# A graph layer on one core: pair copies on ScalarE, moments behind the scans, overflow blocks shared by three tiles

## Chip, cores, metric

One core of a Trainium2 chip runs the kernel. The metric is the device time in microseconds. Before the change it was 1137.12 us, the median of 3 runs (1136.21 to 1140.66).

## What is computed

The reference is one layer of a graph network with a mixer and a mixture of experts, on 3125 nodes with 256 features and 50000 edges:

```python
xn = layernorm(x)
gathered = edge_weight[:, None] * xn[dst]
support = segment_sum(gathered, src, num_segments=3125)
gnn = relu(support @ weight)
mix = linear_attention(xn) @ wo + bo        # 8 heads, feature map elu + 1
x = x + gnn + mix
x = x + moe(layernorm(x))                   # 8 experts, top 2, 256 -> 512 -> 256, exact gelu
```

The part that the change touches is `support @ weight`: for each edge, row `dst` of a table is added, times a weight, into row `src`. The edges come sorted by `dst`, so `src` is in no order, and the kernel must sort them itself.

## The kernel before

**Layout.** The 3125 nodes are 25 tiles of 125 (T = 125, NT = 25). The edges lie as 128 partitions of J = 391, cut into NW = 17 windows of COLS = 23 columns, 2944 edges each. In a window the edges of one tile of `src` (some 118) are to fill one block of 128 slots; what exceeds 128 goes to an overflow block of the tile. So a tile has C = 18 blocks, 17 of windows and one of overflow, and there are NB = 450.

**First stage, the sort (to some 238 us).** VectorE makes moments of x (L1053: `moments`, first for LN_SPLIT = 5 tiles, then for 20, which wait for a second load of x), tile numbers of all edges, the masks edge-in-tile (L1079), the second moments, running counts per tile (25 scans, L1084), six field values per edge (L1088 to L1096: row, two parts of the column number, three bf16 parts of the weight), and from TensorE's counts the overflow starts (L1100 to L1103). Then comes a loop over windows. Its order is written out in `front()` (L100) as positions on a common axis; every engine walks the same sorted list and does its own part of each entry, in order:

- `prefix w` in two halves (positions 10w and 10w+2): TensorE multiplies counts and masks into prefix ranks (L840 to L846); VectorE reduces them (L1111, L1113) and makes the slot keys (L1118 to L1120). TensorE may be one window ahead of VectorE.
- `hot w` (10w+4): VectorE compares 31 keys per partition with the lane numbers (L1126).
- `field w` (10w+4): VectorE multiplies mask and values, six instructions of 600 elements (L1135).
- `place w` (10w+15): TensorE sums 31 products of hot lanes and fields (L856, L859); ScalarE copies the result out (L752).
- `xturn t` and `gee t` (-30+4.5t and -27+4.5t): for a tile of x ScalarE normalizes (L732), TensorE transposes (L869), ScalarE copies (L742), TensorE multiplies with the GNN weight (L879), ScalarE copies the result (L748), and SP stores it in the DRAM table (L575). For the first five tiles the normalization comes ahead of the list.

After the last tile SP writes the zeros of `extra` (L579) and waits for them before its first loads of the second stage. VectorE makes `slot_col`, `slot_row` and `slot_w` out of the places (L1159 to L1162) and releases `slots_set`.

**Second stage (to the end).** `stages()` (L130) is a list of the same kind. Position x is the sum over block x: POOL gathers 128 rows of the table by an indirect DMA into a ring of RING = 12 buffers (L690), TensorE multiplies them with a one-hot matrix (L899), and POOL waits for block x-12 to be consumed. Between the blocks stand the projections of query, key and value (every third block up to position 78), attention, routing per pair of tiles with four indirect stores by POOL (`send`, L699), and 56 expert blocks of 128 rows, each with two layers on TensorE and an adding indirect DMA by POOL (`give`, L709). The aggregate of tile t is taken by VectorE in `keep` at 18(t+1); SP loads its operands two tiles ahead, and loads w2l (L595) after the first two.

Of the kernel before, what the change touches and what calls it, by code (L numbers as in the profile page):

```python
# [18 lines left out]
ALU = mybir.AluOpType  # L19
# [14 lines left out]
SPILL = 8  # L34
LN_SPLIT = 5
# [4 lines left out]
NB = NT * C  # L40
HEADS, HD = 8, 32
# [7 lines left out]
RING = 12  # L49
# [44 lines left out]

def update_of(k):
# [120 lines left out]
def build(nc, x, src, dst, edge_weight, w_gnn, wq, bq, wk, bk, wv, bv, wo, bo, gamma, beta, Wr, br,  # L216
          W1, b1, W2, b2, out):
    ctx = ExitStack()
    with ctx:
# [36 lines left out]
        slot_col = sb("slot_col", [P, NT, C], I32)  # L256

# [21 lines left out]
        over_w = sb("over_w", [P, J], F32, early)  # L279
# [3 lines left out]
        with ExitStack() as placing:  # L283
# [7 lines left out]
            zeros = sb("zeros", [P, 800], F32, placing)  # L291
            src_i = sb("src_i", [P, J], I32, placing)
            tile_i = sb("tile_i", [P, J], I32, placing)
            tile_f = sb("tile_f", [P, J], F32, placing)
            rest = sb("rest", [P, J], F32, placing)
# [5 lines left out]
            below = sb("below", [P, P], F32, placing)  # L301
# [3 lines left out]
            seen = sb("seen", [P, NT, J], BF16, placing)  # L305
            spilled = sb("spilled", [P, NW, NT], F32, placing)
            spill_at = sb("spill_at", [P, NW, NT], F32, placing)
            spill_b = sb("spill_b", [P, NW, NT], BF16, placing)
# [6 lines left out]
            flag = sb("flag", [P, NW, COLS + SPILL], F32, placing)  # L315
# [11 lines left out]

        rows = sb("rows", [P, RING, D])
        onehot = sb("onehot", [P, 2, PART, T])
# [51 lines left out]
        end_at = sb("end_at", [1, NE], I32)  # L381
# [48 lines left out]
        g_stored = [sem(f"g_stored{i}") for i in range(2)]  # L430
        (mask_set, seen_set, spill_set, counted, prefix_mm, half_ranked, hot_set, field_set, placed, place_taken) = map(sem, (
# [5 lines left out]
        slots_set = sem("slots_set")  # L437
# [121 lines left out]
        def _(sp):  # L559
# [96 lines left out]
        def _(pool):  # L656
# [27 lines left out]
            for name, p, q in plan:  # L684
                if name == "sum":
                    x_ = p
                    if x_ >= RING:
                        pool.wait_ge(block_added, x_ - RING + 1)
                        apart(pool, pool_passed)
                    pool.indirect_dma_start(rows[:, x_ % RING, :], None, table,  # L690
                                            bass.IndirectOffsetOnAxis(ap=slot_col[:, x_ // C, x_ % C:x_ % C + 1], axis=0))\
                        .then_inc(row_in[x_ % RING], 16)
# [22 lines left out]
        def _(act):  # L715
# [20 lines left out]
            for name, i, half in front_plan:  # L736
# [6 lines left out]
                if name == "gee":  # L743
# [4 lines left out]
                    act.activation(g_out[0:T, t % 2, :], g_p[0:T, :], ACT.Copy).then_inc(g_copied, 1)  # L748
                if name == "place":
# [75 lines left out]
        def _(pe):  # L825
# [62 lines left out]
            for name, p, q in plan:  # L888
                n = tiles_of(p) if p < PAIRS else 0
                if name == "sum":  # L890
# [7 lines left out]
                    pe.wait_ge(row_in[x_ % RING], 16 * (x_ // RING + 1))  # L898
                    pe.matmul(agg[t % 2][0:T, :], onehot[:, (i * parts_of(0) + part) % 2, x_ % PER_PAIR % PART, :], rows[:, x_ % RING, :],  # L899
# [128 lines left out]
        def _(dve):  # L1028
# [52 lines left out]
            moments(LN_SPLIT, NT, 1)  # L1081
# [14 lines left out]
            s(dve.tensor_tensor(vals[:, 5, 0:J], rest[:, :], vals[:, 4, 0:J], ALU.subtract))  # L1096
# [3 lines left out]
            s(dve.tensor_scalar(spilled[:, :, :], count_w.rearrange("p (w t) -> p w t", w=NW), -float(P), 0.0, ALU.add, ALU.max))  # L1100
            for w in range(1, NW):
                s(dve.tensor_tensor(spill_at[:, w, :], spill_at[:, w - 1, :], spilled[:, w - 1, :], ALU.add))
            dve.tensor_scalar(spill_b[:, :, :], spill_at[:, :, :], float(2 * P), None, ALU.min).then_inc(spill_set, 1)  # L1103

            for name, i, half in front_plan:
# [15 lines left out]
                if name == "hot":  # L1121
                    w = i
                    n = COLS + SPILL
                    if w >= 2:
                        dve.wait_ge(placed, w - 1)
                    dve.tensor_tensor(hot_lane[:, w % 2, :, 0:n], lane_of[:, :, 0:n], key[:, w, 0:n].unsqueeze(1).to_broadcast([P, P, n]),  # L1126
                                      ALU.is_equal).then_inc(hot_set, 1)
                if name == "field":
                    w = i
                    lo, n = w * COLS, COLS  # L1130
                    if w >= 2:
                        dve.wait_ge(placed, w - 1)
                    n = COLS + 1
# [7 lines left out]
            dve.wait_ge(bias_split, 1)  # L1141
            dve.tensor_tensor(bias_rows[P // 4:, :], bias_in[P // 4:, :], bias_rows[P // 4:, :].bitcast(F32), ALU.subtract).then_inc(bias_split, 1)
# [16 lines left out]
            dve.scalar_tensor_tensor(slot_col[:, :, :], by_slot(1), float(P // 2), by_slot(2), ALU.mult, ALU.add)  # L1159
            dve.tensor_copy(slot_row[:, :, :], by_slot(0))  # L1160
# [247 lines left out]
```

## Time and profile before

| | us |
|---|---|
| median of 3 runs | 1137.12 |
| profiled execution | 1139.93 |
| its span, first to last instruction | 1138.0 |
| VectorE busy | 666.4 (59%) |
| TensorE busy | 857.4 (75%) |
| POOL busy | 621.7 (55%) |
| ScalarE busy | 235.5 (21%) |
| mean granted TensorE clock | 0.837 |
| first gather starts, last gather starts | 239.4, 993.0 |

Busy times are averages over stages with different limits: VectorE's share is high in the sort, POOL's in the second stage. The time from the last gather to the end, 145 us, is expert blocks. A wait is put down to the instruction that ended it.

### The profile page before, as it was taken

To read this page: it belongs to the slowest core of one execution; us is meant where nothing else is said; L and a number is where in the kernel's file an instruction comes from. 1 tells how busy PE (TensorE), PEld (TensorE's weight loads), DVE (VectorE), ACT (ScalarE), POOL (GpSimd) and SP (SyncE) were. 2 spreads that over 40 slices of the span, in tenths; PEclk is the share of its full clock that TensorE was granted. 3 is DMA by queue.
4 is the path that set the end of the run, shared out by engine and by line. 5 is a ranking of instruction groups with operands and counts; after the bars stand their busy time and mean duration, and the time that the engine had idled before them with its cause. 6 is when DMAs were issued, how large, how long until landed. Compare 5 with 4: busy or idle time off the path is not lost.

```text
span 1138.0 us, 14896 instructions
## 1 busy us (share of the span) xinstructions
PE 857.4 (75%) x4316; PEld 658.0 (58%) x4316; DVE 666.4 (59%) x1845; ACT 235.5 (21%) x550; POOL 621.7 (55%) x571
## 2 busy tenths in 40 slices
PE   1227766449998577978887788887978887878995
PEld 1115555439997355856665556565756565656774
DVE  6598999946776586565536455464545455552221
ACT  1003310004543120012212111120201121212442
POOL 0000000047777666767777777777777777741332
PEclk9658987769999767579889879697978889878998
DMA  5201121056556733444445444444444454433232
GB/s 157 71 9 33 33 78 54 1 168 194 136 133 165 268 93 97 110 125 118 128 114 131 111 132 117 125 115 124 105 109 123 117 126 114 121 74 72 47 57 33
DMA packets 81313, 120.56 MB, mean 106 GB/s; under 512 B 16593, under 2 KB 62272, under 8 KB 81236
## 3 DMA queue, kind: packets, MB, share of 16 engines
q0 software_dynamic: 36064, 72.86, 26.6%
q1 hardware_dynamic: 40164, 40.53, 11.9%
q10 hardware_dynamic: 5008, 6.22, 1.8%
q8 instruction: 39, 0.64, 0.2%
q14 instruction: 38, 0.31, 0.1%
HBM read 90.96 MB, written 28.55 MB: 105 GB/s over the span
## 4 chain that ended last, share of the span: by engine, by line
PE 38%; DVE 19%; DMA 18%; issue 12%; POOL 10%; ACT 2%; ACTq 1%; SPq 1%; POOLq 1%; DVEq 0%
PE bank L899 11%; DMA rows<-table,slot_col 7%; POOL rows L690 7%; DMA out<-y,x_blk 5%; DVE fields L1135 4%; PE bank L912 4%; DMA x_in<-in_x 3%; POOL out L709 3%; DVE hot_lane L1126 2%; PE bank L909 2%; DVE seen L1084 2%; PE bank L1000 2%; DMA x<-base 2%; PE bank L1009 1%; PE bank L1021 1%
## 5 line engine op out<-in xcount | busy, mean ns | idle before, releaser
L690 POOL DMA_INDIRECT rows<-table,slot_col x450 | 463.0, 1029 | 386.5 <-DVEq L1173 236.1
L899 PE MATMUL bank<-rows,onehot 128*125 128x256 f32 x900 | 304.2, 447 | 89.1 <-DMA rows<-table,slot_col 88.7
L899 PEld LDWEIGHTS bank<-rows,onehot 128*125 128x125 f32 x900 | 172.4, 217 | 138.8 <-DMA rows<-table,slot_col 97.0
L709 POOL DMA_INDIRECT out<-y,x_blk x56 | 91.7, 1638 | 101.3 <-DMA out<-y,x_blk 55.4
L1383 DVE TENSOR_TENSOR h_l<-bank,h_h 128x512 fp32r<-128x512 f32 x56 | 38.7, 691 | 128.7 <-ACT h_h L816 128.6
L699 POOL DMA_INDIRECT routed<-z,to_row x50 | 64.5, 1290 | 23.0 <-issue 21.5
L1188 DVE TENSOR_TENSOR onehot<-lane_row,slot_row 128x750 f32<-128x750 f32 x75 | 70.3, 937 | 8.4 <-PE bank L899 5.3
L1021 PE MATMUL bank<-w2h,h_h 128*128 x224 | 72.4, 323 | 0.0
L1190 DVE TENSOR_TENSOR onehot<-onehot,slot_w 128x750 f32<-128x750 f32 x75 | 70.6, 941 | 2.6
L1135 DVE TENSOR_TENSOR fields<-mask,vals 128x600 bf16<-128x600 bf16 x102 | 70.8, 763 | 0.0
L856 PE MATMUL bank<-fields,hot_lane 128*128 128x150 bf16 x391 | 43.7, 286 | 33.4 <-issue 33.4
L1380 DVE TENSOR_TENSOR x_l<-bank,x_h 128x256 fp32r<-128x256 f32 x56 | 23.3, 417 | 75.3 <-ACT x_h L806 75.3
L1022 PE MATMUL bank<-w2l,h_h 128*128 x224 | 66.4, 296 | 0.0
L1023 PE MATMUL bank<-w2h,h_l 128*128 x224 | 66.3, 296 | 0.0
L856 PEld LDWEIGHTS bank<-fields,hot_lane 128*128 128x128 bf16 x391 | 40.8, 150 | 35.9 <-issue 35.6
L811 ACT ACTIVATE h<-bank 128x512 f32<-128x512 f32 x56 | 33.4, 597 | 131.2 <-PE bank L1002 131.2
L821 ACT ACTIVATE y<-bank,x_blk 128x256 f32<-128x256 f32 x56 | 26.5, 474 | 152.2 <-PE bank L1023 152.2
L1000 PE MATMUL bank<-w1h,x_h 128*128 x112 | 56.0, 500 | 0.0
L879 PE MATMUL bank<-wg_s,xn_all 128*125 128x256 f32 x100 | 35.1, 484 | 20.2 <-ACT xn_all L742 20.2
L1021 PEld LDWEIGHTS bank<-w2h,h_h 128*128 128x128 f32 x224 | 45.4, 202 | 7.6 <-issue 0.9
L1001 PE MATMUL bank<-w1l,x_h 128*128 x112 | 49.4, 441 | 0.0
L1002 PE MATMUL bank<-w1h,x_l 128*128 x112 | 49.3, 441 | 0.0
(243 smaller groups left out, 1512.9 us busy)
## 6 DMA issues: line engine op xcount, KB each, us to landing
x_blk<-routed SPq DMA_DIRECT2D x56, 129.0 KB, 2.8
rows<-table,slot_col POOLq DMA_INDIRECT x450, 3.0
w2l<-in_L_ffn_W SPq DMA_DIRECT2D x8, 512.0 KB, 10.7
w1l<-in_L_ffn_W ACTq DMA_DIRECT2D x8, 512.0 KB
table<-g_out SPq DMA_DIRECT2D x25, 125.0 KB
extra<-zeros SPq DMA_DIRECT2D x8, 390.6 KB
x_keep<-in_x SPq DMA_DIRECT2D x25, 125.0 KB
extra_in<-extra SPq DMA_DIRECT2D x25, 125.0 KB
```

The source lines that it names most:

```text
L690: pool.indirect_dma_start(rows[:, x_ % RING, :], None, table, bass.IndirectOffsetOnAxis(ap=slot_col[:, x_ // C, x_ % C:x_ % C + 1], axis=0))\
L699: pool.indirect_dma_start(routed, bass.IndirectOffsetOnAxis(ap=to_row[0:T, p % 2, b, k:k + 1], axis=0), z[0:T, p % 2, b, k, :], None).then ...
L709: pool.indirect_dma_start(out, bass.IndirectOffsetOnAxis(ap=x_blk[:, k % XBUF, D + 1:ROW].bitcast(I32), axis=0), y[:, k % YBUF, :], None, ...
L856: pe.matmul(place_p[w % 2].rearrange("p (f t) -> p f t", f=FIELDS), hot_lane[:, w % 2, :, j], fields[:, w % 2, :, j // 2, :, j % 2], start ...
L899: pe.matmul(agg[t % 2][0:T, :], onehot[:, (i * parts_of(0) + part) % 2, x_ % PER_PAIR % PART, :], rows[:, x_ % RING, :], start=c == 0, sto ...
L1000: pe.matmul(h_p, x_h[:, k % 2, c, :], high, start=False, stop=False)
L1021: pe.matmul(y_p, h_h[:, c, :], high, start=False, stop=False)
L1022: pe.matmul(y_p, h_h[:, c, :], low, start=False, stop=False)
L1023: m = pe.matmul(y_p, h_l[:, c, :], high, start=False, stop=c == HC - 1)
L1135: m = dve.tensor_tensor(fields[:, w % 2, f, :, :, :], mask[:, :, lo:lo + n].rearrange("p t (a u) -> p a t u", u=2), vals[:, f, lo:lo + n]. ...
L1188: s(dve.tensor_tensor(now, iota_row[:, :].unsqueeze(1).to_broadcast([P, hi - lo, T]), row_of.unsqueeze(2).to_broadcast([P, hi - lo, T]), A ...
L1190: dve.tensor_tensor(now, now, w_of.unsqueeze(2).to_broadcast([P, hi - lo, T]), ALU.mult).then_inc(onehot_set, 1)
```

## The change

- The multiply of a window becomes one instruction of 3600 elements. It reads two new buffers of pairs, `mask_pair` and `vals_pair`, both single. ScalarE fills them by seven copies of 600 elements per window, a new entry `spread w` at position 10w-5, which waits for `field w-1`.
- The second moments move from ahead of the scans to behind the overflow starts.
- `xturn t` and `gee t` move to -40+4t for t < 5 and 8+6.4(t-5) for the others, `gee` 3 behind.
- Three tiles share an overflow block. Their starts are running sums over the tiles; `spill_col` is the sum of the three column numbers. POOL gathers it once per group, into one of two own buffers: 25 x 17 + 9 = 434 gathers. The ring has 10 rows. TensorE still does 450 block products.
- The zeros are written from a buffer of 200 numbers per partition, read four times, in place of 800.
- `flag` is bf16; `over_w`, `below` and `end_at` become aliases of other buffers; the bias subtraction moves into the window loop.

```diff
+SHARE = 3
-RING = 12
+RING = 10
+        at.append((10 * w - 5, 4, "spread", w, 0))
     for t in range(NT):
-        at.append((-30 + 4.5 * t, 5, "xturn", t, 0))
-        at.append((-27 + 4.5 * t, 6, "gee", t, 0))
+        x_ = -40 + 4 * t if t < LN_SPLIT else 8 + 6.4 * (t - LN_SPLIT)
+        at.append((x_, 5, "xturn", t, 0))
+        at.append((x_ + 3, 6, "gee", t, 0))
...
+            mask_pair = sb("mask_pair", [P, (COLS + 1) // 2, NT, 2], BF16, placing)
+            vals_pair = sb("vals_pair", [P, FIELDS, (COLS + 1) // 2, NT, 2], BF16, placing)
...
-                sp.dma_start(extra.rearrange("(p a) n -> p (a n)", p=T)[:, k * w:(k + 1) * w], zeros[0:T, 0:w]).then_inc(zeros_out, 16)
+                sp.dma_start(extra.rearrange("(p a) n -> p (a n)", p=T)[:, k * w:(k + 1) * w].rearrange("p (r n) -> p r n", r=4), zeros[0:T, :].unsqueeze(1).to_broadcast([T, 4, w // 4])).then_inc(zeros_out, 16)
...
                 if name == "sum":
+                    t, c = divmod(p, C)
+                    r = t * NW + c
+                    if c < NW:
+                        if r >= RING:
+                            pool.wait_ge(block_added, sum_of(r - RING) + 1)
+                            apart(pool, pool_passed)
+                        pool.indirect_dma_start(rows[:, r % RING, :], None, table,
+                                                bass.IndirectOffsetOnAxis(ap=slot_col[:, t, c:c + 1], axis=0)).then_inc(row_in[r % RING], 16)
+                    elif t % SHARE == 0:
+                        g = t // SHARE
+                        if g >= 2:
+                            pool.wait_ge(block_added, (g - 1) * SHARE * C)
+                            apart(pool, pool_passed)
+                        pool.indirect_dma_start(spill_rows[:, g % 2, :], None, table,
+                                                bass.IndirectOffsetOnAxis(ap=spill_col[:, g:g + 1], axis=0)).then_inc(spill_in[g % 2], 16)
...
+                if name == "spread":
+                    w = i
+                    lo, n = w * COLS, COLS + 1
+                    if not w:
+                        act.wait_ge(vals_set, 1)
+                    if w:
+                        act.wait_ge(field_set, w)
+                    act.activation(mask_pair[:, :, :, :], mask[:, :, lo:lo + n].rearrange("p t (a u) -> p a t u", u=2), ACT.Copy)
+                    for f in range(FIELDS):
+                        m = act.activation(vals_pair[:, f, :, :, :],
+                                           vals[:, f, lo:lo + n].rearrange("p (a u) -> p a u", u=2).unsqueeze(2).to_broadcast([P, n // 2, NT, 2]), ACT.Copy)
+                    m.then_inc(spread_set, 1)
...
-            moments(LN_SPLIT, NT, 1)
             with nc.allow_low_precision(reason="counts up to 23 are whole numbers that bf16 holds"):
                 for t in range(NT):
                     m = dve.tensor_tensor_scan(seen[:, t, :], first_not[:, :], mask[:, t, 0:J], 0.0, ALU.mult, ALU.add)
...
+            s(dve.tensor_reduce(spill_sum[:, :], spilled[:, :, :].rearrange("p w t -> p t w"), AX.X, ALU.add))
+            n = NT // SHARE * SHARE
+            first, sums = (a.rearrange("p (g i) -> p g i", i=SHARE) for a in (spill_at[:, 0, 0:n], spill_sum[:, 0:n]))
+            for i in range(1, SHARE):
+                s(dve.tensor_tensor(first[:, :, i], first[:, :, i - 1], sums[:, :, i - 1], ALU.add))
             for w in range(1, NW):
                 s(dve.tensor_tensor(spill_at[:, w, :], spill_at[:, w - 1, :], spilled[:, w - 1, :], ALU.add))
             dve.tensor_scalar(spill_b[:, :, :], spill_at[:, :, :], float(2 * P), None, ALU.min).then_inc(spill_set, 1)
+            moments(LN_SPLIT, NT, 1)
...
-                    for f in range(FIELDS):
-                        m = dve.tensor_tensor(fields[:, w % 2, f, :, :, :], mask[:, :, lo:lo + n].rearrange("p t (a u) -> p a t u", u=2),
-                                              vals[:, f, lo:lo + n].rearrange("p (a u) -> p a u", u=2).unsqueeze(2).to_broadcast([P, n // 2, NT, 2]),
-                                              ALU.mult)
-                    m.then_inc(field_set, 1)
+                    dve.wait_ge(spread_set, w + 1)
+                    dve.tensor_tensor(fields[:, w % 2, :, :, :, :].rearrange("p f a t u -> p f (a t u)"),
+                                      mask_pair[:, :, :, :].rearrange("p a t u -> p (a t u)").unsqueeze(1).to_broadcast([P, FIELDS, (COLS + 1) * NT]),
+                                      vals_pair[:, :, :, :, :].rearrange("p f a t u -> p f (a t u)"), ALU.mult).then_inc(field_set, 1)
...
+            dve.wait_ge(cols_set, 1)
+            with nc.allow_low_precision(reason="row numbers under 3125 with zeros"):
+                dve.tensor_reduce(spill_col[:, 0:n // SHARE], slot_col[:, 0:n, NW].rearrange("p (g i) -> p g i", i=SHARE), AX.X, ALU.add)
+                dve.tensor_reduce(spill_col[:, n // SHARE:], slot_col[:, n:NT, NW].rearrange("p (g i) -> p g i", g=1), AX.X, ALU.add)
```

## Rows read from the trace of the kernel before

**Rows 1.** Windows: us, then each engine busy (count), granted TensorE clock, DMA share, GB/s

```profile
199.00:227.00 28.00, 14.05 (x110) 12.63 (x107) 26.80 (x44) 0.96 (x4) 0.00 (x0) 0.70 0.00 1
84.00:233.00 149.00, 98.53 (x730) 80.86 (x729) 138.16 (x229) 27.48 (x71) 0.00 (x0) 0.81 0.11 38
...
510.00:993.00 483.00, 399.10 (x1818) 289.73 (x1817) 245.90 (x773) 82.52 (x172) 377.95 (x345) 0.87 0.47 119
```

**Rows 2.** Timeline of POOL: start us, us, instruction, idle before and its releaser

```profile
610.75 0.95 POOL L690 DMA_INDIRECT rows<-table,slot_col  x1 [0.30 <-issue]
```

**Rows 3.** Waits from 641 to 741 us: total us, times, longest us

```profile
PE bank L899 <- DMA rows<-table,slot_col: 20.2, 16, 3.3
...
POOL rows L690 <- PE bank L899: 3.4, 11, 0.3
```

**Rows 4.** Timeline of VectorE ahead of the sort

```profile
42.13 6.63 DVE L1056 BATCH_NORM_STATS2 stat<-x_in 125x6 f32<-125x256 f32 x20 [14.44 <-DMA x_in<-in_x]
...
52.93 21.67 DVE L1084 TENSOR_TENSOR_SCAN seen<-first_not,mask 128x391 bf16<-128x391 bf16 x25
74.51 0.54 DVE L1088 SCALAR_TENSOR_TENSOR vals<-tile_f,src_f 128x391 bf16<-128x391 f32 x1
...
78.30 0.60 DVE L1100 TENSOR_SCALAR spilled<-bank 128x425 f32<-128x425 f32 x1
78.94 3.49 DVE L1102 TENSOR_TENSOR spill_at<-spill_at,spilled 128x25 f32<-128x25 f32 x16
...
82.77 0.43 DVE L1111 TENSOR_REDUCE rank_f<-bank 128x11 f32<-128x275 f32 x1
```

**Rows 5.** Chain of work at the end of the sort: start us, us, what

```profile
231.58 0.86 PE bank L859 x8
```

**Rows 6.** Timeline of all engines in the sort, three windows of it

```profile
123.29 0.38 ACT L748 ACTIVATE g_out<-bank 125x256 f32<-125x256 f32 x1 [0.60 <-PE bank L879]
123.57 0.59 ACT L732 ACTIVATE x_in<-x_in,rs 125x256 f32<-125x256 f32 x1
...
131.90 4.69 DVE L1135 TENSOR_TENSOR fields<-mask,vals 128x600 bf16<-128x600 bf16 x6
132.01 0.59 ACT L732 ACTIVATE x_in<-x_in,rs 125x256 f32<-125x256 f32 x1
...
132.66 0.43 PE L869 MATMUL bank<-ident,x_in 125*128 125x125 f32 x2 [0.87 <-ACT x_in L732]
133.13 0.38 ACT L742 ACTIVATE xn_all<-bank 128x250 f32<-128x250 f32 x1 [0.52 <-PE bank L869]
...
133.56 1.13 PE L879 MATMUL bank<-wg_s,xn_all 128*125 128x256 f32 x4 [0.47 <-ACT xn_all L742]
...
135.81 0.10 PEld L840 LDWEIGHTS bank<-seen,ones_b 128*128 128x128 bf16 x1
...
136.36 0.25 PE L846 MATMUL bank<-spill_b,ident_b 128*128 128x200 bf16 x1
136.52 1.04 DVE L1111 TENSOR_REDUCE rank_f<-bank 128x11 f32<-128x275 f32 x2
...
138.61 2.29 DVE L1126 TENSOR_TENSOR hot_lane<-lane_of,key 128x3968 bf16<-128x3968 bf16 x1
...
140.82 3.75 DVE L1135 TENSOR_TENSOR fields<-mask,vals 128x600 bf16<-128x600 bf16 x6
```

**Rows 7.** ScalarE groups from 84 to 233 us: busy us, mean ns, idle before

```profile
L752 ACT ACTIVATE places<-bank 128x150 bf16<-128x150 f32 x17 | 5.0, 295 | 91.2 <-PE bank L859 91.2
L755 ACT ACTIVATE bias_rows<-bias_in 40x768 fp32r<-40x768 f32 x1 | 0.8, 832 | 0.0
```

**Rows 8.** Timeline of TensorE at the lower clock

```profile
83.22 1.95 PE L879 MATMUL bank<-wg_s,xn_all 128*125 128x256 f32 x4
```

**Rows 9.** DMA queues from 154 to 185 us: packets, MB, share of 16 engines

```profile
q1 hardware_dynamic: 1170, 3.33, 29.1%
```

**Rows 10.** DMA queues from 110 to 142 us

```profile
q1 hardware_dynamic: 1058, 1.04, 10.8%
```

More of the change, by code:

```diff
@@ L40 @@
 NB = NT * C
+GROUPS = -(-NT // SHARE)
 HEADS, HD = 8, 32
@@ L92, in full_slots, with sum_of @@
     return max(0, -(-(2 * 2 * T * (p + 1) - NE * (P - 1)) // P))
+def sum_of(r):
+    return r // NW * C + r % NW
 def update_of(k):
@@ L256, in build @@
         slot_col = sb("slot_col", [P, NT, C], I32)
+        spill_col = sb("spill_col", [P, GROUPS], I32)
         early = ExitStack()
@@ L290, in build @@
             bias_in = sb("bias_in", [P // 4 + NE, BIAS], F32, placing)
-            zeros = sb("zeros", [P, 800], F32, placing)
+            zeros = sb("zeros", [P, 200], F32, placing)
             src_i = sb("src_i", [P, J], I32, placing)
@@ L294, in build @@
             tile_f = sb("tile_f", [P, J], F32, placing)
+            over_w = tile_f
             rest = sb("rest", [P, J], F32, placing)
@@ L300, in build @@
             big_b = sb("big_b", [P, P], BF16, placing)
-            below = sb("below", [P, P], F32, placing)
+            below = rest[:, 0:P]
             below_b = sb("below_b", [P, P], BF16, placing)
@@ L305, in build @@
             seen = sb("seen", [P, NT, J], BF16, placing)
+            mask_pair = sb("mask_pair", [P, (COLS + 1) // 2, NT, 2], BF16, placing)
+            vals_pair = sb("vals_pair", [P, FIELDS, (COLS + 1) // 2, NT, 2], BF16, placing)
             spilled = sb("spilled", [P, NW, NT], F32, placing)
             spill_at = sb("spill_at", [P, NW, NT], F32, placing)
+            spill_sum = sb("spill_sum", [P, NT], F32, placing)
             spill_b = sb("spill_b", [P, NW, NT], BF16, placing)
@@ L314, in build @@
             places = sb("places", [P, C, FIELDS, NT], BF16, placing)
-            flag = sb("flag", [P, NW, COLS + SPILL], F32, placing)
+            flag = sb("flag", [P, NW, COLS + SPILL], BF16, placing)
             count = sb("count", [P, 3], F32, placing)
@@ L328, in build @@
         rows = sb("rows", [P, RING, D])
+        spill_rows = sb("spill_rows", [P, 2, D])
         onehot = sb("onehot", [P, 2, PART, T])
@@ L380, in build @@
         many = sb("many", [P, NE])
-        end_at = sb("end_at", [1, NE], I32)
+        end_at = other_rank[0:1, 0, :].bitcast(I32)
         fill = rows[:, :, :].rearrange("p a n -> p (a n)")[:, 0:(NE + 1) * ROW].rearrange("p (e n) -> p e n", e=NE + 1)
@@ L436, in build @@
             "over_step"))
-        slots_set = sem("slots_set")
+        slots_set, cols_set = sem("slots_set"), sem("cols_set")
+        spill_in = [sem(f"spill_in{i}") for i in range(2)]
         row_in = [sem(f"row_in{c}") for c in range(RING)]
@@ L897, in _ @@
                         pe.wait_ge(onehot_set, i * parts_of(0) + part + 1)
-                    pe.wait_ge(row_in[x_ % RING], 16 * (x_ // RING + 1))
-                    pe.matmul(agg[t % 2][0:T, :], onehot[:, (i * parts_of(0) + part) % 2, x_ % PER_PAIR % PART, :], rows[:, x_ % RING, :],
+                    if c < NW:
+                        r = t * NW + c
+                        pe.wait_ge(row_in[r % RING], 16 * (r // RING + 1))
+                        from_rows = rows[:, r % RING, :]
+                    else:
+                        g = t // SHARE
+                        pe.wait_ge(spill_in[g % 2], 16 * (g // 2 + 1))
+                        from_rows = spill_rows[:, g % 2, :]
+                    pe.matmul(agg[t % 2][0:T, :], onehot[:, (i * parts_of(0) + part) % 2, x_ % PER_PAIR % PART, :], from_rows,
                               start=c == 0, stop=c == C - 1).then_inc(block_added, 1)
@@ L1158, in _ @@
             dve.wait_ge(place_taken, NW + 1)
-            dve.scalar_tensor_tensor(slot_col[:, :, :], by_slot(1), float(P // 2), by_slot(2), ALU.mult, ALU.add)
+            dve.scalar_tensor_tensor(slot_col[:, :, :], by_slot(1), float(P // 2), by_slot(2), ALU.mult, ALU.add).then_inc(cols_set, 1)
             dve.tensor_copy(slot_row[:, :, :], by_slot(0))
+            n = NT // SHARE * SHARE
+            dve.wait_ge(cols_set, 1)
+            with nc.allow_low_precision(reason="row numbers under 3125 with zeros"):
+                dve.tensor_reduce(spill_col[:, 0:n // SHARE], slot_col[:, 0:n, NW].rearrange("p (g i) -> p g i", i=SHARE), AX.X, ALU.add)
+                dve.tensor_reduce(spill_col[:, n // SHARE:], slot_col[:, n:NT, NW].rearrange("p (g i) -> p g i", g=1), AX.X, ALU.add)
             s(dve.tensor_tensor(slot_w[:, :, :], by_slot(3), by_slot(4), ALU.add))
```

18 lines of the change are left out of this document (5 added, 13 removed).

## The prediction

> **What bounds the kernel now.** I read the span by stages. The stage windows [rows 1] show two regimes. From 84 to 233 us, while the edges are sorted into slots, VectorE is busy 138.16 of 149 us and TensorE 98.53: VectorE sets the pace. From 510 to 993 us, where the last gather starts, POOL shows 377.95 us busy in 345 instructions. Each starts 0.30 us after the end of the one before [rows 2], and 377.95 + 345 x 0.30 = 481.5 of 483 us: POOL is full. A gather costs it 0.95 + 0.30 = 1.25 us from start to start. In the 100 us from 641 on TensorE waits 20.2 us for gathered rows, while POOL's longest wait for a block to be consumed is 0.3 us, its ordinary gap [rows 3]: the ring of 12 never holds POOL there. From the first gather to some 350 us TensorE is busy all the time with the projections, so fewer gathers bring nothing there.
>
> Ahead of the sort VectorE stands idle 14.44 us, from 27.69 to 42.13, for the large load of x, does the 20 moments until 52.93, and then scans [rows 4]. The last placing matmul ends at 231.58 + 0.86 = 232.44 us [rows 5].
>
> **The change, part by part.** The sum is made against the profiled execution, 1139.9 us around a span of 1138.0, which is 2.8 us over the median of the runs (1137.1).
>
> *Moments behind the scans.* The scans start at 27.7 and end at 49.4 (21.67 us [rows 4]). The field values (74.51 to 78.30, 3.8 us) reach 53.2, the spill clamp 0.64 more. New are a sum over 128x425 (at most the 0.60 us of the clamp of that size) and two small adds, 0.22 us each by the 16 existing ones (3.49 us). The 16 adds and the last minimum bring 58.7. The moments take 52.93 - 42.13 = 10.8 us: VectorE starts ranking at 69.5, 13.3 us before today's 82.77. The x load, landed at 42.1, is no longer waited for.
>
> *The fused multiply.* The six multiplies of a window (600 elements each, inner runs of 2) take 3.75 us in even windows and 4.69 in odd ones [rows 6]. One multiply of 3600 dense bf16 elements is nearest to the dense bf16 compare of 3968 in 2.29 us: 2.1 us. Its upper bound is what the six cost now, 4.2.
>
> *The spreads.* ScalarE gets seven copies of 600 elements per window. The 150-element bf16 copy takes 295 ns and the 768-element one 832 [rows 7]; the line between them gives 686 ns for 600, and ScalarE overlaps neighbours by 0.10 us (123.29, 0.38 long, and the next at 123.57 [rows 6]): 7 x 0.59 + 0.1 = 4.2 us. Strided pairs may cost more: the alignment of the same pairs moves the VectorE multiply from 3.75 to 4.69 us, 1.25 times, which gives an upper bound of 5.3 us. I take 4.2, as six of the seven read one pair over and over.
>
> In isolation this would be hidden: between two multiplies VectorE has 2.1 us of ranking (136.52 to 138.61) and 2.2 of hot lanes, 4.3 in all, and a window would take 4.3 + 2.1 = 6.4 us in place of (232.4 - 82.8 - 2.9) / 17 = 8.6.
>
> *But the queues are in order, and the spread is in the same ScalarE queue as the tile turns.* The pair buffers are single, so spread w waits for the multiply of window w-1. It stands in the plan at 10w-5, with tile turns at 8 + 6.4(t-5), t from 5 on. TensorE does the second prefix half of window w at 10w+2, behind any turn placed before it. In each of windows 1 to 13 exactly one turn stands between 10w-5 and 10w+2 (8, 20.8, 27.2, 40, 46.4, 59.2, 65.6, 78.4, 91.2, 97.6, 110.4, 116.8, 129.6). Its normalization is behind the spread on ScalarE; its transposes wait for that; the prefix waits behind the transposes; VectorE waits for the prefix. So a loop closes: multiply w-1, spread w, turn, prefix w, rank, hot lane, multiply w.
>
> Priced by the rows of one turn [rows 6]: spread 4.2; normalization to transposes 0.65 (132.01 to 132.66); to the copy 0.47; to the product with the GNN weight 0.43; that product 1.1; second prefix half 0.8 (135.81 to 136.61); its ranking and keys 1.5; hot lanes 2.2; multiply 2.1. That is 13.5 us. Where that product comes after the prefix (windows 2, 4, 6, 9, 11, 13) it drops out, but in some the earlier tile's output copy (0.28) comes first: 12.2. Seven windows of the first kind and six of the second give 167.7 us; in windows 5, 6, 7, 12 and 13 the first prefix half and its ranking are behind the turn too, 0.5 us each, 2.5. TensorE is slower when it idles: with 14.05 of 28 us busy the granted clock was 0.70 [rows 1], 60% of the time at the lower of its two levels (1.2 and 2.4 GHz), at which the product took 1.95 us [rows 8] against 1.13, and the transposes and prefix, by the same ratio of 1.7, some 0.9 more together. That adds (0.8 + 0.9) x 0.6 = 1.0 to seven windows and 0.5 to six, 10 us at most; half of it, 5, since [rows 6], whose product took 1.13 us, come from such a burst of turns too.
>
> Sum: ranking starts at 69.5; window 0 takes 6.4 (75.9); 167.7 + 2.5 + 5 = 175.2 for windows 1 to 13; windows 14 to 16 have no turns, 3 x 6.4 = 19.2; the last placing 2.9. That is 273.2 in place of 232.4: **+41 us**. The recast column numbers (two small reductions and a wait) add 0.5; the narrower flags and the moved bias subtraction lie in VectorE's idle time or beside the last placing, 0; so do smaller aliases and end_at, which change addresses alone.
>
> *Zeros.* SP writes them after the last tile is stored, now at about 250 us in place of 154. From 154 to 185 us the queue moved 1170 packets, 3.33 MB, at 29.1% of 16 engines [rows 9]: 0.123 us a packet of 3.2 KB. The new packets are a quarter as long and four times as many. The nearest row are the 1 KB packets of the tile stores: 1058 at 10.8% of 16 engines in 32 us [rows 10], 0.052 us each. 4000 of them are 208 us of engine time; the old ones had 144 and took 29 us, some 5 engines, so the new ones take 42 and end at 292, with the slots ready at 280. SP's first loads come 12 us late, of which 18 blocks of projections and sums before tile 0 is closed hide all. At the old price per packet it would be 100 us, and the loads 70 late; that end stays among the rivals.
>
> *Gathers.* 16 of 450 go. POOL is full from tile 9 on; of tiles 9 to 24 ten lose their own overflow gather (10, 11, 13, 14, 16, 17, 19, 20, 22, 23): 10 x 1.25 = **-12.5 us**. Bounds: 0, if TensorE becomes the pace, and 16 x 1.25 = 20. TensorE has 483 - 399 = 84 us idle in the stretch [rows 1] and needs only 2.7% more, so it stays behind POOL. Ring 10 with two extra buffers costs at most 2 blocks of lead once, 2.5 us; POOL's waits above say 0. Sends and gives stay in their places; the tail after the last gather moves as a whole.
>
> Net: +41 + 0.5 - 12.5 = +29, so 1169 against the profiled execution and **1166 us** against the median.
>
> **Rivals.** (a) *Faster: the turns are not in the path.* If normalizations could run ahead of the spread, windows last 6.4 us: 76 + 16 x 6.4 + 2.9 = 181, 51 us sooner, and with the gathers 1137 + 0.5 - 51 - 12.5 = 1074. For it: VectorE's busy share says its work is the pace. Against: plan order on one in-order queue. The two kernels tie in the front where windows 1 to 13 average (232.4 + 12 - 75.9 - 22.1)/13 = 11.3 us, gathers included; mine is 13.5. 8%.
> (b) *The spread is dearer.* 5.3 us each adds 1.1 x 16 = 18 us: 1184; with a multiply at 4.2 too, 1200 and more. The Trainium skill, SBUF — State Buffer, section "Door 1: The DMA port swizzle", says that a 16-byte line wants two hits and that each change of line costs; the mask copy takes just two elements per line. By that rule the mask copy alone would be dear, and mostly in odd windows: one of seven copies, 1168. The rows agree in direction, 3.75 against 4.69 us. 12%.
> (c) *Zeros at 0.123 us a packet:* the loads 70 us late, some 20 covered: about 1215. 4%.
> (d) *Sharing overflow blocks brings nothing*, TensorE paces the gathers: 1178. 10%.
> (e) *TensorE at full clock and everything else equal, gathers at their 20 us:* 1153. 10%.
> Forecast itself 56%.
>
> **Numbers.** 0.5% is about what a measurement of this kernel can tell, 5.7 us. Faster holds (a) and a little for a turn chain a third shorter than I priced, 0.09; same 0.03; slower 0.88. The range from 1146 to 1203 leaves out (a), (c) and the far end of (b).
>
> **What the next profile would show.** Right: VectorE busy well under 80% between 76 and 270 us, its ranking waiting for the second prefix half; ScalarE spread copies near 590 ns apart; windows alternating near 13.5 and 12.2 us, then three near 6.4; first ranking at 69.5; POOL still at 1.25 us per gather, with the gathers some 12.5 us shorter. Wrong: windows under 11 us while tiles are turned, multiplies over 3 us, TensorE no longer waiting for rows, or tile 0 closed late because of SP.

## The result: slower by 3.9%, and the profile after

The changed kernel takes 1181.8 us (median of 4, 1178.7 to 1183.0) against 1136.7 of the kernel before on the same chips: ratio 1.0386, 95% interval 1.0354 to 1.0418, some 44 us. The forecast was slower, 1166 us.

```profile
span 1179.9 us, 14916 instructions
PE 848.5 (72%) x4316; PEld 651.0 (55%) x4316; DVE 632.4 (54%) x1765; ACT 308.4 (26%) x669; POOL 607.0 (51%) x555
```

No engine is busier than 72%. VectorE does 34 us less work than before, ScalarE 73 more, and the span is 41.9 us longer. So the time is in waits. The windows (columns as in [rows 1]) say in which stage:

```profile
76.00:258.00 182.00, 94.59 (x605) 73.48 (x606) 77.75 (x106) 85.56 (x165) 0.00 (x0) 0.72 0.05 15
500.00:1033.00 533.00, 439.45 (x2032) 325.17 (x2031) 287.64 (x926) 87.96 (x183) 414.29 (x379) 0.87 0.46 120
```

In windows 1 to 13 of the sort VectorE is busy 77.75 of 182 us (43%), where it had 138.16 of 149 in [rows 1]. The second stage looks as before: POOL 414.29 + 379 x 0.30 = 528 of 533 us. What TensorE, VectorE and ScalarE's spread wait for, from 76 to 258 us (total us, times, longest us):

```profile
PE bank L905 <- ACT x_in L756: 102.1, 13, 21.8
DVE rank_f L1159 <- PE bank L877: 63.5, 9, 8.7
ACT mask_pair L780 <- DVE fields L1184: 41.3, 13, 19.0
DVE rank_f L1159 <- PE bank L882: 37.4, 13, 6.5
```

That is 63.5 + 37.4 = 100.9 us of waits for the two halves of the prefix. TensorE's transposes wait 102.1 us, once for each of the 13 turns, for the normalization that stands behind a spread. ScalarE's spread in turn waits for VectorE's multiply. These waits are the sides of a loop. One turn of it, window 3, in the timeline of all engines:

```profile
101.42 2.03 DVE L1184 TENSOR_TENSOR fields<-mask_pair,vals_pair 128x3600 bf16<-128x3600 bf16 x1
...
103.48 0.88 ACT L780 ACTIVATE mask_pair<-mask 128x600 bf16<-128x600 bf16 x1 [0.44 <-DVE fields L1184]
104.27 3.65 ACT L782 ACTIVATE vals_pair<-vals 128x600 bf16<-128x600 bf16 x6
107.82 0.58 ACT L756 ACTIVATE x_in<-x_in,rs 125x256 f32<-125x256 f32 x1
108.46 0.68 PE L905 MATMUL bank<-ident,x_in 125*128 125x125 f32 x2 [6.47 <-ACT x_in L756]
...
109.17 0.38 ACT L766 ACTIVATE xn_all<-bank 128x250 f32<-128x250 f32 x1 [0.77 <-PE bank L905]
109.60 2.07 PE L915 MATMUL bank<-wg_s,xn_all 128*125 128x256 f32 x4
109.63 0.45 DVE L1159 TENSOR_REDUCE rank_f<-bank 128x11 f32<-128x275 f32 x1 [6.19 <-PE bank L877]
111.47 0.46 PE L876 MATMUL bank<-seen,ones_b 128*128 128x300 bf16 x1
...
112.55 0.47 DVE L1159 TENSOR_REDUCE rank_f<-bank 128x12 f32<-128x300 f32 x1 [2.47 <-PE bank L882]
...
114.06 2.29 DVE L1174 TENSOR_TENSOR hot_lane<-lane_of,key 128x3968 bf16<-128x3968 bf16 x1
...
116.27 2.03 DVE L1184 TENSOR_TENSOR fields<-mask_pair,vals_pair 128x3600 bf16<-128x3600 bf16 x1
...
128.69 2.02 DVE L1184 TENSOR_TENSOR fields<-mask_pair,vals_pair 128x3600 bf16<-128x3600 bf16 x1
```

Read it as a chain, start to start: multiply 2.06, spread 4.34, normalization 0.64, transposes 0.71, copy 0.43, product 1.87, prefix 1.08, ranking and keys 1.51, hot lanes 2.21. The sum, 14.85 us, is all of 116.27 - 101.42: each step starts where the one before it ends, and only the first half of the prefix (108.93 to 109.60) and some of the copies on ScalarE lie beside others. Window 4 has the product behind the prefix, and its multiply starts 12.4 us later, at 128.69.

The start of the sort, on VectorE, and the stretch in it that the load of x no longer holds up (answers to [rows 4]):

```profile
69.38 0.18 DVE L1106 SCALAR_TENSOR_TENSOR rs<-mv,rs 125x20 f32<-125x20 f32 x1
69.48 1.05 DVE L1159 TENSOR_REDUCE rank_f<-bank 128x11 f32<-128x275 f32 x2
```

Instructions of one line: duration min/median/max in ns, first to last start in us. The first three are of the changed kernel: the fused multiply, the gathers, and the aggregate of a tile taken by VectorE. The fourth is that aggregate in the kernel before:

```profile
L1184 DVE TENSOR_TENSOR fields<-mask_pair,vals_pair x17: 2025/2026/2034, 74.1 to 276.0; 128x3600 bf16<-128x3600 bf16 x17
```
```profile
L708 POOL DMA_INDIRECT rows<-table,slot_col x425: 942/953/1809, 289.6 to 1031.7; - x142
```
```profile
L1251 DVE TENSOR_TENSOR extra_in<-bank,extra_in x25: 411/423/426, 328.8 to 1045.0; 125x256 f32<-125x256 f32 x25
```
```profile
L1200 DVE TENSOR_TENSOR extra_in<-bank,extra_in x25: 414/424/426, 273.9 to 1003.6; 125x256 f32<-125x256 f32 x25
```

With the first gather at 239.4 before, the 41.9 us of the two spans split into: sort, 289.6 - 239.4 = +50.2; first gather to tile 0, 39.2 against 34.5 = +4.7; tile 0 to tile 24, 716.2 against 729.7 = -13.5; the rest, 134.9 against 134.4 = +0.5.

### The profile page after: what moved, and what is told of

Its sections match the earlier page's. It is cut to its first block, busy times and chain, and to the rows that moved or that the text cites. A ratio compares the mean times of both kernels' runs of the same rounds, so it can differ in the third digit from the quotient of the medians.

```text
span 1179.9 us, 14916 instructions
## 1 busy us (share of the span) xinstructions
PE 848.5 (72%) x4316; PEld 651.0 (55%) x4316; DVE 632.4 (54%) x1765; ACT 308.4 (26%) x669; POOL 607.0 (51%) x555
## 4 chain that ended last, share of the span: by engine, by line
PE 44%; DVE 16%; DMA 12%; issue 10%; POOL 7%; ACT 6%; SPq 4%; ACTq 1%; POOLq 0%; DVEq 0%
PE bank L942 11%; DMA rows<-table,slot_col 7%; POOL rows L708 4%; ACT vals_pair L782 4%; PE bank L955 3%; POOL out L733 3%; PE bank L1043 3%; PE bank L1064 3%; DVE fields L1184 2%; SPq L595 2%; PE bank L1052 2%; DVE seen L1126 2%; PE bank L1044 2%; PE bank L1045 2%; PE bank L1066 2%
## 5 line engine op out<-in xcount | busy, mean ns | idle before, releaser
L708 POOL DMA_INDIRECT rows<-table,slot_col x425 | 441.5, 1039 | 441.0 <-DVEq L1224 286.4
L942 PE MATMUL bank<-rows,onehot 128*125 128x256 f32 x850 | 284.2, 442 | 87.2 <-DMA rows<-table,slot_col 86.6
L942 PEld LDWEIGHTS bank<-rows,onehot 128*125 128x125 f32 x850 | 160.0, 214 | 133.1 <-DMA rows<-table,slot_col 99.3
L905 PE MATMUL bank<-ident,x_in 125*128 125x125 f32 x50 | 15.6, 411 | 122.8 <-ACT x_in L756 122.3
L905 PEld LDWEIGHTS bank<-ident,x_in 125*128 125x128 f32 x50 | 7.8, 203 | 129.4 <-ACT x_in L756 108.0
L1239 DVE TENSOR_TENSOR onehot<-lane_row,slot_row 128x750 f32<-128x750 f32 x75 | 70.2, 937 | 12.4 <-PE bank L942 9.7
L1159 DVE TENSOR_REDUCE rank_f<-bank 128x11 f32<-128x275 f32 (+1 forms) x34 | 15.5, 456 | 101.5 <-PE bank L877 63.5
L782 ACT ACTIVATE vals_pair<-vals 128x600 bf16<-128x600 bf16 x102 | 62.0, 686 | 0.0
L915 PE MATMUL bank<-wg_s,xn_all 128*125 128x256 f32 x100 | 42.8, 572 | 17.9 <-ACT xn_all L766 17.9
L1043 PE MATMUL bank<-w1h,x_h 128*128 x112 | 53.5, 477 | 0.0
L955 PE MATMUL bank<-w_in,xn_all 128*125 128x256 f32 x200 | 48.0, 383 | 0.0
## 6 DMA issues: line engine op xcount, KB each, us to landing
w2l<-in_L_ffn_W SPq DMA_DIRECT2D x8, 512.0 KB, 11.2
```

Source lines behind the costliest of these rows:

```text
L708: pool.indirect_dma_start(rows[:, r % RING, :], None, table, bass.IndirectOffsetOnAxis(ap=slot_col[:, t, c:c + 1], axis=0)).then_inc(row_i ...
L782: m = act.activation(vals_pair[:, f, :, :, :], vals[:, f, lo:lo + n].rearrange("p (a u) -> p a u", u=2).unsqueeze(2).to_broadcast([P, n // ...
L955: m = pe.matmul(o[0:T, :], xt[:, k, :], w[:, k, :], start=k == 0, stop=k == KD - 1)
L1043: pe.matmul(h_p, x_h[:, k % 2, c, :], high, start=False, stop=False)
L1239: s(dve.tensor_tensor(now, iota_row[:, :].unsqueeze(1).to_broadcast([P, hi - lo, T]), row_of.unsqueeze(2).to_broadcast([P, hi - lo, T]), A ...
```

## The experiments

The theory is the loop. Its rivals: ScalarE simply has too much to do beside the turns, in whatever order; or the late moments and the new turn places cost the time, not the spread. "Last multiply" below is the end of the last multiply in the profile, the start of a fused one plus its 2.0 us; in the changed kernel 278.0 us. The length of a window is the time from the start of one multiply to the start of the next.

**e1_no_spread.** The six multiplies of before, the rest changed.

```diff
-        at.append((10 * w - 5, 4, "spread", w, 0))
-                if name == "spread":
...
-                    dve.wait_ge(spread_set, w + 1)
...
+                    for f in range(FIELDS):
+                        m = dve.tensor_tensor(fields[:, w % 2, f, :, :, :], mask[:, :, lo:lo + n].rearrange("p t (a u) -> p a t u", u=2),
+                                              vals[:, f, lo:lo + n].rearrange("p (a u) -> p a u", u=2).unsqueeze(2).to_broadcast([P, n // 2, NT, 2]),
+                                              ALU.mult)
+                    m.then_inc(field_set, 1)
```

> The changed kernel with the six VectorE multiplies of before and no spread entry; moments behind the scans, turns at their new places, shared overflow blocks. Theory (the loop multiply, spread, turn, prefix costs the time): windows go back to 8.9 and 7.9 us by turns, the last multiply ends near 211 to 217 us in place of 278, and with the gathers' 10 us the kernel takes 1106 to 1115 us. Rival (the new turn places or the late moments cost it, not the spread): the last multiply stays beyond 240 us and the kernel above 1140 us.

1114.1 us, ratio 0.980 (0.978 to 0.983), last multiply at 213.8. The rival on moments and turn places falls: those parts with the gathers are worth some 22 us of gain. The spread as placed, fused multiply included, costs the rest, 66 us.

**e2_order.** Nothing but places in the list.

```diff
-        at.append((10 * w - 5, 4, "spread", w, 0))
+        at.append((10 * w + 3, 1, "spread", w, 0))
-        x_ = -40 + 4 * t if t < LN_SPLIT else 8 + 6.4 * (t - LN_SPLIT)
+        x_ = -40 + 4 * t if t < LN_SPLIT else 12 + 5 * (t - LN_SPLIT)
-        at.append((x_ + 3, 6, "gee", t, 0))
+        at.append((x_ + (3 if t < LN_SPLIT else 6), 6, "gee", t, 0))
```

> The changed kernel with other places in the front list and nothing else: the spread of window w at 10w+3, behind the second prefix half, the turns of the later tiles at 12+5(t-5), the product with the GNN weight 6 behind. No turn that waits for spread w is now ahead of prefix w. Theory: windows with turns take 8.5 to 9.9 us, those without 6.5, the last multiply ends at 200 to 212 us, and the kernel takes 1100 to 1115 us. Rival (ScalarE's seven copies are too much work beside the turns, whatever the order): windows stay above 12 us, the kernel above 1160 us.

1105.7 us, ratio 0.972 (0.968 to 0.976), last multiply at 202.8, all windows between 6.5 and 9.9 us. The fused multiply (first to last start):

```profile
L1184 DVE TENSOR_TENSOR fields<-mask_pair,vals_pair x17: 2028/2034/2035, 74.0 to 200.8; 128x3600 bf16<-128x3600 bf16 x17
```

The same instructions in another order take 76 us less, so ScalarE's amount of work is not the cause.

**e3_norm_ahead.** All places as changed; each tile normalized one turn early.

```diff
                 if name == "xturn" and i >= LN_SPLIT:
-                    norm_x(max(i, LN_SPLIT), i + 1)
+                    norm_x(i if i == LN_SPLIT else i + 1, min(i + 2, NT))
```

> The changed kernel with all places as they are, but ScalarE normalizes a tile one turn early, so that transposes do not wait for a spread; the copy of the transposes, and so the product with the GNN weight, still do. Theory: windows 2, 4, 6, 9, 11 and 13, where that product stands behind the prefix, fall to 6.5 us; the seven others stay or grow to 14 to 17; the last multiply ends at 250 to 262 us, the kernel takes 1155 to 1168 us. Rival (ScalarE's amount of work): all windows stay between 12 and 15 us, 1180 us.

1168.9 us, ratio 1.029 (1.026 to 1.031), last multiply at 263.9. The starts of the multiplies of windows 2 to 6, from the timeline of VectorE:

```profile
95.25 2.03 DVE L1184 TENSOR_TENSOR fields<-mask_pair,vals_pair 128x3600 bf16<-128x3600 bf16 x1
114.60 2.03 DVE L1184 TENSOR_TENSOR fields<-mask_pair,vals_pair 128x3600 bf16<-128x3600 bf16 x1
121.05 2.03 DVE L1184 TENSOR_TENSOR fields<-mask_pair,vals_pair 128x3600 bf16<-128x3600 bf16 x1
141.63 2.03 DVE L1184 TENSOR_TENSOR fields<-mask_pair,vals_pair 128x3600 bf16<-128x3600 bf16 x1
148.09 2.03 DVE L1184 TENSOR_TENSOR fields<-mask_pair,vals_pair 128x3600 bf16<-128x3600 bf16 x1
```

These are steps of 19.4, 6.5, 20.6 and 6.5 us. In the whole trace the six windows with the product behind the prefix (2, 4, 6, 9, 11, 13) take 6.5 to 6.6 us, and the seven with it ahead (1, 3, 5, 7, 8, 10, 12) take 14.1 to 20.6. A mere excess of work on ScalarE would not pick out the six windows that the queue order names. Most of the long ones exceed the 14 to 17 us that I expected, and the kernel is just above its range. In window 3, the product left over from window 2 comes first (96.22), the placing behind it holds ScalarE's copy of the places back to 101.78, and only then, at 102.71, does the spread start. Window 14, which inherits the last product, takes 11.2 us.

**e8_four_copies.** Three of the seven copies left out.

```diff
-                    for f in range(FIELDS):
+                    for f in range(3 if w else FIELDS):
                         m = act.activation(vals_pair[:, f, :, :, :],
```

> The changed kernel, but in windows 1 to 16 ScalarE makes four of the seven copies; the three parts of the weight are those of window 0 in all windows, which changes no count and no address. Theory (the spread lies whole in the loop of windows 1 to 13): each of these is 1.8 us shorter, the last three stay near 6.5 (VectorE's own work), the last multiply ends at 253 to 256 us, the kernel takes 1157 to 1160 us. Rival (only the wait for the turn counts and part of the spread is covered): above 1168 us.

1160.5 us, ratio 1.019 (1.016 to 1.023). This kernel leaves out the weights of all windows but the first, so it serves for timing alone. Its last multiply ends at 253.5: 24.5 us less, 1.8 in each of 13 windows and 0.3 in each of the last three. The spread lies whole in the loop. The whole kernel gains only 21, because tile 0 is closed later (see e9).

**e7_moments_first.** The second moments ahead of the scans again.

```diff
+            moments(LN_SPLIT, NT, 1)
             with nc.allow_low_precision(reason="counts up to 23 are whole numbers that bf16 holds"):
...
-            moments(LN_SPLIT, NT, 1)
```

> The changed kernel with the second moments ahead of the scans again. Theory: VectorE waits 14.4 us for the load of x, the first multiply ends at 89 to 90 us in place of 76.1, everything after moves with it, 1193 to 1197 us. Rival (the early turns then fill the wait, or turns could start sooner and the windows shorten): under 1188 us.

1196.2 us, ratio 1.050 (1.047 to 1.054), last multiply at 292.0, 14.0 us later. VectorE waits 13.9 us for x, and the windows are as long as in the changed kernel to 0.2 us. Moving the moments behind the scans is worth what the wait for x was.

**e4_gather_450.** The shared block gathered once for every tile; TensorE takes it from the buffer `t % 2` accordingly.

```diff
-                    elif t % SHARE == 0:
+                    else:
-                        if g >= 2:
-                            pool.wait_ge(block_added, (g - 1) * SHARE * C)
+                        if t >= 2:
+                            pool.wait_ge(block_added, (t - 1) * C)
-                        pool.indirect_dma_start(spill_rows[:, g % 2, :], None, table,
+                        pool.indirect_dma_start(spill_rows[:, t % 2, :], None, table,
```

> The changed kernel, but POOL gathers the shared overflow block once for every tile, 450 gathers again, into the same two buffers. Theory: POOL is full from tile 9 on, so the gathers take 10 to 12.5 us longer, 1192 to 1194 us. Rival (TensorE paces the second stage): 1182 us, no difference.

1196.4 us, ratio 1.052 (1.049 to 1.055), some 15 us more than the changed kernel, somewhat over the expected 10 to 12.5. The aggregates of the tiles (columns as above):

```profile
L1251 DVE TENSOR_TENSOR extra_in<-bank,extra_in x25: 414/425/426, 330.1 to 1061.0; 125x256 f32<-125x256 f32 x25
```

Tile 0 to 24 takes 730.9 us in place of 716.2, the 729.7 of the kernel before. POOL's number of gathers paces the stage.

**e5_before_ring10.** From first to last gather e4 took 1051.1 - 289.6 = 761.5 us, the kernel before 753.6, with the same number. Was it the ring?

```diff
-RING = 12
+RING = 10
```

> The kernel before with a ring of 10 rows in place of 12 and nothing else. With 450 gathers again and the ring of 10, the changed kernel's gathers took 761.5 us from first to last, against 753.6 of the kernel before. Theory (the smaller ring costs lead): this kernel takes 5 to 9 us longer than before, 1142 to 1146 us. Rival (the ring is never the limit, as the prediction had it; the 8 us come from elsewhere): 1136 to 1139 us.

1139.7 us against 1139.1 in the same rounds, ratio 1.002 (1.000 to 1.004). The theory falls; the ring of 10 costs the kernel before nothing that can be measured, by the interval at most some 4 us. The 8 us are no slower pace: by the aggregates, e4 takes 330.1 - 289.6 = 40.5 us to tile 0, 6.0 more than before the change, and only 1.2 more from there to tile 24.

**e9_zeros_early.** Where do the 4.7 us up to tile 0 come from? In the changed kernel, from 290 to 328 us, VectorE waits 7.3 us for a store of queries that SP issues behind its own late loads:

```profile
DVE q_out L1273 <- DMA q_dram<-q_out: 7.3, 1, 7.3
```

```diff
                     sp.dma_start(in_tile(table, t), g_out[0:T, t % 2, :]).then_inc(g_stored[t % 2], 16)
+                    if t == 12:
+                        sp.wait_ge(zeros_set, 1)
+                        for k in range(8):
...
-            sp.wait_ge(zeros_set, 1)
-            for k in range(8):
```

> The changed kernel, but SP issues the zeros of the extra table behind the store of tile 12 in place of tile 24. In the changed kernel the first 18 blocks took 38 us against 34 before, with a 7.3 us wait of VectorE for a store of queries that SP issues behind its late loads. Theory (the prediction was wrong that lateness of SP hides): tile 0 is summed after 34 us again, the kernel takes 1176 to 1179 us. Rival (the first tile is slow for another reason, the clock of TensorE): 1181 to 1183 us.

1186.1 us, ratio 1.040 (1.037 to 1.043). Tile 0 comes 333.2 - 299.1 = 34.1 us after the first gather, as before the change: the late zeros were the cause. The other profiles agree. Where SP's first load starts 0.9 to 1.0 us ahead of the first gather (before, e1, e2, e5, e6, e9, e10), tile 0 follows after 33.7 to 35.0 us; where it starts 3.2 to 3.5 behind (changed kernel, e3, e4, e7), after 39.1 to 40.6; at 4.9 behind (e8), after 42.5. The rival of the clock does not fit: from the first gather to tile 0 the granted clock was 0.80 before the change and 0.81 after it. But the whole kernel is not faster, and both ranges missed. SP needs 27 us to issue them, so the store of tile 13 comes late, ScalarE's copy of tile 15 waits 10.19 us for its buffer, and window 8 takes 25.3 us in place of 14.9. Timelines of SP and of ScalarE:

```profile
151.71 27.26 SPq L596 DMA_DIRECT2D extra<-zeros  x8
```
```profile
189.25 0.38 ACT L773 ACTIVATE g_out<-bank 125x256 f32<-125x256 f32 x1 [10.19 <-DMA table<-g_out]
```

The same kind of loop again, through SP's queue this time.

**e10_vector_spread.** The copies on VectorE.

```diff
-                if name == "spread":
...
                 if name == "field":
+                    dve.tensor_copy(mask_pair[:, :, :, :], mask[:, :, lo:lo + n].rearrange("p t (a u) -> p a t u", u=2))
+                    for f in range(FIELDS):
+                        m = dve.tensor_copy(vals_pair[:, f, :, :, :],
...
+                    m.then_inc(spread_set, 1)
                     dve.wait_ge(spread_set, w + 1)
```

> The changed kernel with the seven spread copies on VectorE itself, ahead of the fused multiply, and no spread entry on ScalarE. If VectorE copies pairs at the speed of its dense bf16 operations (a mask of 391 took 0.175 us from start to start), the seven cost 1.6 us, windows take 8.0 us, the last multiply ends near 207 us and the kernel takes about 1107 us, below the 1114 of six multiplies. If the pairs bring the copies down to one element per cycle (0.63 us each), the seven cost 4.4 us, windows take 10.8 us, 253 us and about 1155 us.

1116.1 us, ratio 0.978 (0.975 to 0.982): between my two cases, nearer to the first. Groups of VectorE from 76 to 210 us (busy us, mean ns):

```profile
L1177 DVE TENSOR_TENSOR fields<-mask_pair,vals_pair 128x3600 bf16<-128x3600 bf16 x16 | 32.5, 2033 | 0.6
L1173 DVE COPY vals_pair<-vals 128x600 bf16<-128x600 bf16 x90 | 29.0, 392 | 0.0
...
L1171 DVE COPY mask_pair<-mask 128x600 bf16<-128x600 bf16 x15 | 7.2, 480 | 0.0
```

The means hide two kinds of window. A values copy takes some 310 ns in even windows (0.24 us from start to start) and some 470 in odd ones (0.39), whose columns start at an odd element. Seven copies take 1.8 and 2.8 us, 2.3 on average, and with the 2.0 of the multiply this is what six multiplies cost.

**e6_order_ahead.** e2's places and e3's early normalization.

```diff
+        at.append((10 * w + 3, 1, "spread", w, 0))
...
+        x_ = -40 + 4 * t if t < LN_SPLIT else 12 + 5 * (t - LN_SPLIT)
+        at.append((x_ + (3 if t < LN_SPLIT else 6), 6, "gee", t, 0))
...
+                    norm_x(i if i == LN_SPLIT else i + 1, min(i + 2, NT))
```

> The reordered front list (spread at 10w+3, turns at 12+5(t-5)) with each tile normalized one turn early. Theory: the windows with turns lose part of what is over 6.5 us, 7 to 8.2 in place of 8.4 to 9.9; the last multiply ends at 190 to 197 us and the kernel takes 1096 to 1101 us. Rival (the rest over 6.5 us is not the wait for the normalization): 1103 to 1108 us as without it.

1084.5 us, ratio 0.954 (0.951 to 0.957): 52 us faster than before, 96 faster than the changed kernel, and better than I expected; the last multiply ends at 187.2. Its sort from 76 to 187 us (columns as in [rows 1]), and a turn in its timeline:

```profile
76.00:187.00 111.00, 83.54 (x704) 73.53 (x704) 96.06 (x130) 94.12 (x186) 0.00 (x0) 0.91 0.18 52
```
```profile
102.58 2.03 DVE L1184 TENSOR_TENSOR fields<-mask_pair,vals_pair 128x3600 bf16<-128x3600 bf16 x1 [0.80 <-ACT vals_pair L782]
...
104.51 0.25 PE L882 MATMUL bank<-spill_b,ident_b 128*128 128x200 bf16 x1
104.53 1.05 DVE L1159 TENSOR_REDUCE rank_f<-bank 128x11 f32<-128x275 f32 x2
...
104.81 1.03 PE L915 MATMUL bank<-wg_s,xn_all 128*125 128x256 f32 x4
...
105.29 0.92 ACT L780 ACTIVATE mask_pair<-mask 128x600 bf16<-128x600 bf16 x1
...
109.92 2.03 DVE L1184 TENSOR_TENSOR fields<-mask_pair,vals_pair 128x3600 bf16<-128x3600 bf16 x1
```

TensorE ends the prefix at 104.76, before the spread has begun, and VectorE ranks as soon as its multiply ends. Windows 2 to 10 take 7.1 to 7.3 us. VectorE (96 of 111 us) and ScalarE (94 of 111) are both nearly full, and TensorE, less idle, has a granted clock of 0.91 in place of the changed kernel's 0.72 (windows 1 to 13) or 0.75 (to its last multiply).

## Why the prediction was right, and where it was off

The mechanism was right: the queue order closes a loop of multiply, spread, turn, prefix. e2 removes it by order alone, e3 opens just the windows that the order names, e8 shows the spread in it at full price. By its terms:

- *Start.* Ranking was to start at 69.5 us; it starts at 69.48. The first multiply ends at 76.1, forecast 75.9.
- *Fused multiply.* 2.1 us forecast, 2.03 measured.
- *Spread.* 4.2 us forecast, 4.34 measured. A values copy takes 686 ns, the number that the line between the two ScalarE rows gave. The Trainium skill, ScalarE: Activation LUTs, section "What ACT_TABLE_LOAD costs", gives 186 ns + 0.833 ns per element for an ACTIVATE with immediate scale and bias. An estimate from it for 600 elements is 686 ns too, and the trace agrees. The mask copy takes 0.88 us in odd and 0.73 in even windows; as rival (b) had it, for that copy alone, and worth 0.1 us a window. The Trainium skill, SBUF — State Buffer, section "Door 1: The DMA port swizzle", says that each access that crosses to a new 16-byte line pays a penalty. The trace agrees in direction, 0.73 and 0.88 us against 0.686, but no run separates this from another cause of the difference.
- *Windows 1 to 13.* Forecast 175.2 us, measured 258.3 - 76.1 = 182.2. The 7.0 us over the forecast are three terms, and the largest is mis-sized, that for TensorE's clock: I gave it 5 us, half of its bound of 10, and by what the other two leave it took about the whole 10. In window 3 the transposes took 0.71 for 0.47, the product 1.87 for 1.1, the prefix 1.08 for 0.8, so 1.3 of the 1.4 us over the forecast 13.45. Before each of the 13 turns TensorE had waited 5.9 us or more for the normalization behind the spread, and the mean granted clock of the stretch was 0.72, near the 0.70 that I assumed. But the average is not what counts. The step "come from such a burst of turns too" fails: the seven products on the path are the first after the wait and took 2.07 us each, as at the lower of the two levels (1.95 in [rows 8]), while the products later in the same windows took 1.06. The second term: the odd windows' spread of 4.34 us is 0.14 over the 4.2, 1.0 us in seven windows. The third: the moved bias subtraction was put at 0, in VectorE's idle time. In window 5 it stands between the hot lanes (141.78) and the multiply (145.08), where VectorE waits for nothing, and adds 1.1 us.
- *Windows 14 to 16.* 19.2 forecast, 19.7 measured (258.3 to 278.0), with VectorE waiting 0.2 to 0.4 us for the spread.
- *End of the sort.* From the last multiply to the first gather 10.4 us forecast (2.9 for the last placing, then 7.0 as before, and 0.5), 11.6 measured. The 2.9 was too small: before the change, too, the last placing ended 4.0 us after the last multiply (228.45 to 232.44).
- *Zeros.* The step "hide all" fails. SP's first load came at 292.8, where 292 was forecast, partly by luck: the zeros started 5 us later and took 38 in place of 42. As the sort ended later than forecast, this was 3 us behind the first gather and not 12. Yet 4.7 us were lost. SP issues w2l behind those loads and the first store of queries behind w2l, and VectorE's next queries wait for that store. e9 shows that the late zeros are the cause.
- *Gathers.* -12.5 forecast; -13.5 in the profiles from tile 0 to 24, some -15 in the timed e4. Ring 10 was put at 0, and e5 shows no cost in the kernel before.

In profile time the forecast was 41.3 for the sort, 0 for the start of the second stage and -12.5 for the rest; measured are 50.2, 4.7 and -13.5. The first two, 8.9 and 4.7 us, less 1.0 on the gathers and with 0.5 in the tail, are the 13 us by which the forecast was short in profile time. In medians it is 1181.8 against 1166, 16 us: I took off 2.8 because the profiled execution before was that far over its median, and the one after (1181.69) is not. Rival (a) was excluded for this order, but the size of it was real: e6 is at 1084.5 where (a) had 1074. Rivals (d) and (e) fall: e4 shows that POOL still paces, and the clock was not full. Of (c) little is left, 38 us for the zeros in place of 29 before the change and not 100.

One rule speaks for the other engine. The Trainium skill, ScalarE: Activation LUTs, section "Rules for kernel authors", says to do relu, max, min, add and mul on VectorE, up to about 3 times as fast per element in bf16 for an operation with one source. A copy is work of the same kind, and the rows agree in direction, 392 ns against 686. The time does not follow: with VectorE the bound, the copies there give 1116 us (e10), and on ScalarE, in an order that leaves VectorE free, 1084.5 (e6). The order of e10 explains little of this difference, as VectorE is busy 133.8 us of its 141 us sort and so has only 7 us to gain.

## What to carry over

Before work is moved to an idle engine, write down what else stands in that engine's queue, and follow each wait through every in-order queue back to its start; a share of 21% busy says nothing about this. A single buffer turns the move into a loop: place the entries that the consumer needs next ahead of the wait for the buffer. A second copy of the pair buffers might open the loop as well; no run here tried it. Where a wait leaves TensorE idle, price what follows it at the lower clock, and not at the mean of the stretch: here that was 2.07 us for a product in place of 1.06.

## What was not expected of the hardware

In e6 TensorE's clock is higher too. With 704 matmul records in 111 us (76 to 187), against 712 in 202 us (76 to 278) of the changed kernel, the mean granted clock was 0.91 in place of 0.75, and a product took 1.03 us where the changed kernel paid 2.07 on its path. How much of e6's gain is due to the clock, no run separates. Eight DMAs of zeros hold SP's queue longer when their runs are short. SP's timelines, before the change (runs of 3200 bytes) and after it (800 bytes, four times as many), each with the first load that follows:

```profile
154.09 12.10 SPq L579 DMA_DIRECT2D extra<-zeros  x8
238.41 0.30 SPq L589 DMA_DIRECT2D x_keep<-in_x  x1
```
```profile
255.03 27.53 SPq L595 DMA_DIRECT2D extra<-zeros  x8
292.84 0.31 SPq L605 DMA_DIRECT2D x_keep<-in_x  x1
```

VectorE's copy of 600 bf16 elements repeated in pairs took 392 ns and one with strided pairs 480, against 686 and 811 on ScalarE, all as means. On VectorE the first is some 310 ns in even windows and some 470 in odd ones; on ScalarE it is 686 in both (684 to 701).
